# Pair attention over 33 fields: VectorE makes two chunks' high parts behind each product, ScalarE three chunks', column copies behind the lookups

## The chip, the core and the metric

The kernel runs on one core of a Trainium2 chip. The metric is the device time of one execution in microseconds, as the median of several runs. Beside it there is one profiled execution, from which every row below is taken.

## What is computed

For each of 1024 samples 33 embedding rows of 128 numbers are looked up. All 528 pairs of fields are multiplied, each product goes through a 128x128 layer with relu, the result is scored against the sample's own vector, and the softmax over the 528 scores weights the products. A small tower of three layers follows.

```python
e = jnp.stack([tbl_0[ids[:, 0]], ..., tbl_32[ids[:, 32]]], axis=1)          # 1024 x 33 x 128
row, col = np.triu_indices(33, k=1)                                          # 528 pairs
inner = e[:, row] * e[:, col]
fm = relu(einsum('bpd,ad->bpa', inner, attn_W) + attn_b)
scores = einsum('ba,bpa->bp', gnn_feature, fm)
attn = softmax(scores, axis=1)
attn_output = einsum('bp,bpd->bd', attn, inner) * 100.0
z = concatenate([gnn_feature, attn_output], axis=1)
h = concatenate([z, gnn_feature], axis=1)
y = relu(relu(h @ W_top1 + b_top1) @ W_top2 + b_top2) @ W_top3
```

## The kernel before, in words

Work goes in 256 **sets** of 4 samples. Four sets make a **block** (64 of them), 32 sets (8 blocks) make a **tile** of 128 samples. Each engine has its program written out by hand, and semaphores join them; rings of three buffers (x, high, low, fm) tie set s to set s-3.

A set's pair products are x, 128 partitions by 2112 columns, that is six chunks of 352. The layer's product is needed in full fp32. The first chunk (PLAIN) is multiplied as fp32 (L697). The other five (1760 columns, SPLIT) are split into a high and a low part and take three fast passes each (L687, L688, L689). high is minus x rounded (`high = -x` in type fp32r); low is `x + high`.

Who makes what, for set s:

- VectorE: `product(s)` (L409, 2112 columns). `end_high(s)` (L416) makes high of the last chunk, 352 columns. `remainder(s)` (L423) makes low of the first `by_dve(s)` columns: 1056 where the set is one of the first eight of its tile, 1232 in the other 24.
- ScalarE: `make_high(s)` (L565) makes high of the first 1408 columns (BY_ACT). `relu` (L557) empties PSUM, twice in each set.
- DMAs make the rest of low, 704 or 528 columns: SyncE's queue copies x to low (`copy_end`, L258) as soon as the product is there, and GpSimd's queue adds high to it (`end_remainder`, L335). The adding DMA waits for the copy, for end_high and for make_high, since its columns reach into ScalarE's.
- GpSimd also issues one indirect lookup in each set (`gather_set`, L304, nine sets ahead) and once in each block clears and copies the columns of `gnn_col` that the scores are multiplied with (`set_columns`, L326 and L327).
- TensorE: `main_a(s)` is the plain chunk and the first two split chunks; `main_b(s)` the other three, and waits for the adding DMA ahead of its second chunk. With every even set e come `side` (once in a block: transposes of the next block's fields, L769, and the weighted sums of an earlier tile, L755) and the scores of sets e-2 and e-1 (L739).

The product of set s waits until `main_a(s-3)` is done; `end_high(s)`, `make_high(s)`, `remainder(s)` and `copy_end(s)` wait for `main_b(s-3)`. VectorE's order for a pair of sets e, e+1 is: product(e+2), end_high(e+2), remainder(e+1), at a block's start the sums of `side_sums` (L431, L436), at a tile's start `softmax_max` (L452, L455), product(e+3), remainder(e+2), `softmax_scale` (L462), end_high(e+3), and at two later pairs of a tile `softmax_turn` (L470).

Of the kernel before, what the change touches and what calls it, by code (L numbers as in the profile page):

```python
# [10 lines left out]
def dlrm_tower_kernel(nc, gnn_t, ids_cols, table_base, table, w_top1, b_top1, w_top2, b_top2, w_top3, attn_w_t,  # L11
# [16 lines left out]
    SETS = BATCH // GROUPS  # L28
    TILES = BATCH // P
    TSETS = P // GROUPS  # L30
# [10 lines left out]
    CHUNK = HALF // 3  # L41
    PLAIN = CHUNK
    SPLIT = 2 * HALF - PLAIN
    BY_ACT = SPLIT - CHUNK
    X_RING, SPLIT_RING, FM_RING = 3, 3, 3
    FIELD_RING, EMB_RING, EMB_SEMS = 12, 13, 4
    WHOLE = 2
# [12 lines left out]
    with ExitStack() as ctx:  # L60
# [159 lines left out]
        def split(s):  # L220

            return s - WHOLE + 1

        def by_dve(s):

            return SPLIT - 2 * CHUNK + (CHUNK // 2 if s % TSETS >= 2 * BSETS else 0)

        def split_uses(s):

            return len(range(WHOLE + (s - WHOLE) % SPLIT_RING, s + 1, SPLIT_RING))  # L230
# [12 lines left out]
        @block.sync  # L243
        def _(sp):
            sp.dma_start(ids_raw, ids_cols).then_inc(index_loaded, 16)
            sp.dma_start(attn_w[:, :], attn_w_t).then_inc(consts_loaded, 16)
            sp.dma_start(attn_bias[:, :], attn_b).then_inc(consts_loaded, 16)

            for v in range(BSETS):
                sp.wait_ge(first_gathered[v], 16)  # L250
            sp.dma_start(gnn[:, :], gnn_t).then_inc(gnn_loaded, 16)

            def copy_end(s):

                sp.wait_ge(product_ready, formed(s))
                if s >= SPLIT_RING + WHOLE:
                    sp.wait_ge(main_done, 2 * (s - SPLIT_RING) + 2)
                sp.dma_start(low[:, s % SPLIT_RING, by_dve(s):SPLIT].bitcast(fp32),  # L258
                             x[:, s % X_RING, PLAIN + by_dve(s):2 * HALF]).then_inc(end_copied[s % SPLIT_RING], 16)

            def fill_diag(T, part):

                sp.wait_ge(weights_turned, 2 * (T + 1))
                wait(sp, final_filled, TBLOCKS * T + 2 * (part - 1))
                for g in range(GROUPS):
                    q, at = slice(TSETS * g, TSETS * (g + 1)), DIAG_PART * (part % 2)
                    sp.dma_start(diag[q, at:at + DIAG_PART, g, :],
                                 normed_t[q, DIAG_PART * part:DIAG_PART * (part + 1), :]).then_inc(
                                     diag_filled[part % 2], 16)

            w1_parts, w2_parts = w_top1.rearrange("(k p) n -> k p n", p=P), w_top2.rearrange("(k p) n -> k p n", p=P)

            def load_tower(part):

                if part < 3:
                    sp.dma_start(w1[:, part, :], w1_parts[part]).then_inc(tower_loaded, 16)
                elif part < TOWER_PARTS - 3:
                    sp.dma_start(w2[:, part - 3, :], w2_parts[part - 3]).then_inc(tower_loaded, 16)
                else:
                    to, source = ((w3, w_top3), (b1, b_top1), (b2, b_top2))[part - TOWER_PARTS + 3]  # L280
                    sp.dma_start(to[:, :], source).then_inc(tower_loaded, 16)

            for s in range(WHOLE, SETS):
                copy_end(s)
                T, t = s // TSETS - 1, s % TSETS
                if T < 0 and 0 <= s - FIRST_LOAD < TOWER_PARTS:
                    load_tower(s - FIRST_LOAD)
                if T >= 0 and t == 7:
                    fill_diag(T, 0)
                elif T >= 0 and t > DIAG_PART and t % DIAG_PART == 1:  # L290
                    fill_diag(T, t // DIAG_PART)
            flat = out.rearrange("b o -> o b")
            sp.wait_ge(layer_copied, TOWER_JOBS.index(lanes[0]) + 1)
            for g in range(GROUPS):
                sp.dma_start(flat[:, LANE * g:LANE * (g + 1)], result[TSETS * g:TSETS * g + 1, :]).then_inc(stored, 16)
            sp.wait_ge(layer_copied, len(TOWER_JOBS))
            sp.dma_start(flat[:, BATCH - P:BATCH], last_result[:, :]).then_inc(stored, 16)
            sp.wait_ge(stored, 16 * (GROUPS + 1))

        @block.gpsimd  # L300
        def _(pool):
# [28 lines left out]
            def end_remainder(s):  # L330

                pool.wait_ge(end_copied[s % SPLIT_RING], 16 * split_uses(s))
                pool.wait_ge(end_high_made, split(s))
                pool.wait_ge(high_made, split(s))
                nc.gpsimd.dma_start(out=low[:, s % SPLIT_RING, by_dve(s):SPLIT].bitcast(fp32),  # L335
                                    in_=high[:, s % SPLIT_RING, by_dve(s):SPLIT].bitcast(fp32),
                                    accum_op=ALU.add).then_inc(end_made[s % SPLIT_RING], 16)

            nc.gpsimd.memset(ident[:, :], 0.0).then_inc(ident_zeroed, 1)
# [13 lines left out]
            set_columns(0)  # L353
            for s in range(WHOLE, SETS):
                end_remainder(s)
                if (s + 2) % BSETS == 0 and s + 2 < SETS:
                    set_columns((s + 2) // BSETS)

                for ahead in (2 * s + 4, 2 * s + 5) if 2 * s + 5 <= s + AHEAD else (s + AHEAD,):
                    n = ahead // BSETS  # L360
                    if n < BLOCKS:

                        wait(pool, final_filled, n - EMB_RING + 1)
                        gather_set(ahead, gathered[n % EMB_SEMS])
                if s % TSETS == 2 * BSETS and s // TSETS + 1 < TILES:
                    gather_last(s // TSETS + 1)
                if s == 3 * BSETS:
# [7 lines left out]
        def _(dve):  # L375
# [36 lines left out]
            def end_high(s):  # L412
                if s >= SPLIT_RING + WHOLE:
                    dve.wait_ge(main_done, 2 * (s - SPLIT_RING) + 2)
                dve.wait_ge(product_ready, formed(s))
                nc.vector.tensor_scalar(high[:, s % SPLIT_RING, BY_ACT:SPLIT], x[:, s % X_RING, PLAIN + BY_ACT:2 * HALF],  # L416
                                        -1.0, None, ALU.mult).then_inc(end_high_made, 1)

            def remainder(s):
                dve.wait_ge(high_made, split(s))  # L420
                if s >= SPLIT_RING + WHOLE:
                    dve.wait_ge(main_done, 2 * (s - SPLIT_RING) + 2)
                nc.vector.tensor_tensor(low[:, s % SPLIT_RING, 0:by_dve(s)], x[:, s % X_RING, PLAIN:PLAIN + by_dve(s)],  # L423
                                        high[:, s % SPLIT_RING, 0:by_dve(s)].bitcast(fp32), ALU.add).then_inc(
                                            low_made, 1)

            def final(n, banks):
# [62 lines left out]
            for e in range(0, SETS, 2):  # L490
# [10 lines left out]
                    softmax_max(T - 1)  # L501
                if e + 3 < SETS:
                    product(e + 3)
                if e + 2 < SETS:
                    remainder(e + 2)
                if t == 0 and T >= 1:
                    softmax_scale(T - 1)
                if e + 3 < SETS:
                    end_high(e + 3)
                if e == 0:  # L510
                    remainder(3)
                if t in (2, 4) and T >= 1:
# [22 lines left out]
        def _(act):  # L535
# [25 lines left out]
            def make_high(s):  # L561
                act.wait_ge(product_ready, formed(s))
                if s >= SPLIT_RING + WHOLE:
                    act.wait_ge(main_done, 2 * (s - SPLIT_RING) + 2)
                nc.scalar.activation(high[:, s % SPLIT_RING, 0:BY_ACT], x[:, s % X_RING, PLAIN:PLAIN + BY_ACT],  # L565
                                     ACT.Copy, scale=-1.0).then_inc(high_made, 1)

            def copy_side(m):
# [59 lines left out]
            for e in range(0, SETS, 2):  # L628
# [18 lines left out]
                if t == 2 and T >= 1:  # L647
                    normalize(T - 1, 2)
                    normalize(T - 1, 3)
                relu("A", e + 1)  # L650
                if e == 0:
                    make_high(2)
                if t == 0 and T >= 1:
                    normalize(T - 1, 0)
            relu("B", SETS - 1)
# [249 lines left out]
```

## Time and profile before

| | us |
|---|---|
| median of 3 runs | 1210.14 (1206.3 to 1211.63) |
| profiled execution | 1209.88, of which the span of the trace is 1208.1 |
| TensorE busy (matmuls) | 1189.6 |
| VectorE busy | 1122.0 |
| ScalarE busy | 987.1 |
| GpSimd busy | 822.7 |

The profiled execution is an ordinary one, 0.3 us under the median. The granted TensorE clock is full over the whole span. TensorE's busy time counts overlapping ends of pipelined matmuls, so 98% doesn't mean that it never waits. VectorE's instructions overlap at their ends too, so the distance between two starts is less than the duration.

### The profile page before, as it was taken

Reading aid. Unit: us, or ns where it says so; the run is one execution under the profiler, and the core shown is the slowest. Engines: PE = TensorE matmul, PEld = TensorE weight load, DVE = VectorE, ACT = ScalarE, POOL = GpSimd, SP = SyncE. Lnnn points to the kernel's source line nnn. Section 1 sums busy time; section 2 is a strip of 40 time slices with the busy share of each in tenths; the row PEclk is TensorE's granted clock in tenths of the full one; section 3 lists DMA queues with packets and bytes.
Section 4 is the critical chain, followed back from the end, with each engine's and each line's share of the span. In section 5 each row is a group of like instructions: output and inputs, shape, how many; then the busy total and the mean of one; then the engine's idle time right before and its main releaser. Section 6 shows DMA issues by size and latency. Waiting matters only on the chain.

```text
span 1208.1 us, 24664 instructions
## 1 busy us (share of the span) xinstructions
PE 1189.6 (98%) x9378; PEld 946.1 (78%) x9378; DVE 1122.0 (93%) x952; ACT 987.1 (82%) x1049; POOL 822.7 (68%) x654
## 2 busy tenths in 40 slices
PE   8999999999999999999999999999999999999999
PEld 6777777787788887887777887787877877788866
DVE  6899999999999999999999999999999999999953
ACT  5888898888888888788878889788888888888864
POOL 8877868676687675877668776877767677577300
PEclk9999999999999999999999999999999999999999
DMA  4667576565765667565666566665576565766520
GB/s 110 167 159 166 136 173 158 141 143 144 167 159 140 138 163 167 135 149 142 157 161 147 131 146 172 148 149 139 137 179 148 135 145 144 172 147 144 135 46 1
DMA packets 114350, 173.26 MB, mean 143 GB/s; under 512 B 43701, under 2 KB 44474, under 8 KB 114234
## 3 DMA queue, kind: packets, MB, share of 16 engines
q0 software_dynamic: 45024, 91.59, 40.0%
q1 hardware_dynamic: 69066, 80.11, 19.7%
q8 instruction: 75, 1.23, 0.4%
q14 instruction: 41, 0.34, 0.1%
q10 hardware_dynamic: 144, 0.00, 0.0%
HBM read 19.34 MB, written 0.00 MB: 16 GB/s over the span
## 4 chain that ended last, share of the span: by engine, by line
PE 74%; DMA 7%; issue 6%; POOL 5%; ACT 4%; DVE 3%; SPq 0%; DVEq 0%; POOLq 0%; ACTq 0%
PE main_psum L687 15%; PE scores_psum L739 15%; PE main_psum L689 13%; PE main_psum L688 13%; PE main_psum L697 10%; DMA low<-high 6%; PE main_psum L755 4%; POOL emb L304 3%; PE main_psum L836 2%; ACT high L565 2%; PE main_psum L769 2%; DVE x L409 2%; POOL low L335 1%; DMA low<-x 1%; ACT fm L557 1%
## 5 line engine op out<-in xcount | busy, mean ns | idle before, releaser
L557 ACT ACTIVATE fm<-main_psum,attn_bias 128x1056 f32<-128x1056 f32 x512 | 583.6, 1140 | 181.2 <-PE main_psum L689 178.9
L409 DVE TENSOR_TENSOR x<-fields 128x2112 f32<-128x2112 f32 (+1 forms) x257 | 601.2, 2340 | 2.2 <-ACT fields L581 1.9
L304 POOL DMA_INDIRECT emb<-table,index x256 | 516.8, 2019 | 67.9 <-issue 58.7
L687 PE MATMUL main_psum<-high,minus_w_high 128*128 128x352 f32 x1270 | 495.1, 390 | 12.7 <-DMA low<-high 8.9
L335 POOL DMA_DIRECT2D low<-high x254 | 238.8, 940 | 265.3 <-ACT high L565 205.6
L689 PE MATMUL main_psum<-low,attn_w_high 128*128 128x352 f32 x1270 | 412.3, 325 | 0.0
L688 PE MATMUL main_psum<-high,minus_w_low 128*128 128x352 f32 x1270 | 411.7, 324 | 0.0
L423 DVE TENSOR_TENSOR low<-x,high 128x1232 fp32r<-128x1232 f32 (+1 forms) x254 | 354.0, 1394 | 30.8 <-ACT high L565 27.2
L565 ACT ACTIVATE high<-x 128x1408 fp32r<-128x1408 f32 x254 | 349.9, 1377 | 2.4 <-DVE x L409 2.4
L687 PEld LDWEIGHTS main_psum<-high,minus_w_high 128*128 128x128 f32 x1270 | 239.5, 189 | 105.8 <-issue 29.3
L688 PEld LDWEIGHTS main_psum<-high,minus_w_low 128*128 128x128 f32 x1270 | 239.6, 189 | 26.2
L739 PE MATMUL scores_psum<-fm,gnn_col 128*32 128x264 f32 x4096 | 254.4, 389 | 0.0
L689 PEld LDWEIGHTS main_psum<-low,attn_w_high 128*128 128x128 f32 x1270 | 239.1, 188 | 0.0
L697 PE MATMUL main_psum<-x,attn_w 128*128 128x352 f32 x520 | 204.6, 476 | 0.1
L739 PEld LDWEIGHTS scores_psum<-fm,gnn_col 128*32 128x32 f32 x4096 | 120.4, 110 | 93.2 <-issue 14.6
L416 DVE TENSOR_SCALAR high<-x 128x352 fp32r<-128x352 f32 x254 | 96.9, 381 | 13.8 <-DVE x L409 0.5
L697 PEld LDWEIGHTS main_psum<-x,attn_w 128*128 128x128 f32 x520 | 86.3, 189 | 13.2 <-ACT fm L557 0.4
L327 POOL COPY gnn_col<-gnn 128x16 f32<-128x16 f32 x64 | 71.5, 1116 | 0.0
L755 PE MATMUL main_psum<-diag,emb 128*128 128x132 f32 x480 | 64.2, 277 | 0.2 <-ACT fm L557 0.2
L755 PEld LDWEIGHTS main_psum<-diag,emb 128*128 128x128 f32 x480 | 59.0, 191 | 2.0 <-issue 1.5
L431 DVE TENSOR_TENSOR weighted<-main_psum,fields 128x528 f32<-128x528 f32 x60 | 42.1, 701 | 18.4 <-PE main_psum L755 18.3
L436 DVE TENSOR_REDUCE attn_out<-weighted 128x16 f32<-128x528 f32 x64 | 45.0, 703 | 2.2
(69 smaller groups left out, 365.1 us busy)
## 6 DMA issues: line engine op xcount, KB each, us to landing
low<-x SPq DMA_DIRECT2D x192, 264.0 KB
low<-high POOLq DMA_DIRECT2D x192, 264.0 KB
low<-x SPq DMA_DIRECT2D x62, 352.0 KB
low<-high POOLq DMA_DIRECT2D x62, 352.0 KB
emb<-table,index POOLq DMA_INDIRECT x256, 2.6
diag<-normed_t SPq DMA_DIRECT2D x112, 33.0 KB
w<-w_top SPq DMA_DIRECT2D x3, 256.0 KB, 3.8
gnn<-gnn_t SPq DMA_DIRECT2D x1, 512.0 KB, 3.5
```

Source lines behind the costliest of these rows:

```text
L304: nc.gpsimd.indirect_dma_start(out=emb[:, n % EMB_RING, v, :], out_offset=None, in_=table, in_offset=bass.IndirectOffsetOnAxis(ap=index[:, ...
L335: nc.gpsimd.dma_start(out=low[:, s % SPLIT_RING, by_dve(s):SPLIT].bitcast(fp32), in_=high[:, s % SPLIT_RING, by_dve(s):SPLIT].bitcast(fp32 ...
L409: nc.vector.tensor_tensor(to.rearrange("p (g k i) -> p g k i", g=rows, k=SHIFTS), left, right, ALU.mult).then_inc(product_ready, 1)
L423: nc.vector.tensor_tensor(low[:, s % SPLIT_RING, 0:by_dve(s)], x[:, s % X_RING, PLAIN:PLAIN + by_dve(s)], high[:, s % SPLIT_RING, 0:by_dve ...
L557: nc.scalar.activation(fm[:, s % FM_RING, HALF * part:HALF * (part + 1)].rearrange("p (c n) -> p c n", c=3), main_psum[:, at:at + 3, 0:CHU ...
L565: nc.scalar.activation(high[:, s % SPLIT_RING, 0:BY_ACT], x[:, s % X_RING, PLAIN:PLAIN + BY_ACT], ACT.Copy, scale=-1.0).then_inc(high_made, 1)
L687: nc.tensor.matmul(to, minus_w_high[:, :], h, start=True, stop=False)
L688: nc.tensor.matmul(to, minus_w_low[:, :], h, start=False, stop=False)
L689: return nc.tensor.matmul(to, attn_w_high[:, :], l, start=False, stop=True)
L697: last = nc.tensor.matmul(main_psum[:, at + c, 0:CHUNK], attn_w[:, :], x[:, s % X_RING, CHUNK * c:CHUNK * (c + 1)], start=True, stop=True)
L739: last = nc.tensor.matmul(scores_psum[TSETS * g:TSETS * (g + 1), c, 0:BANKED], gnn_col[:, n % 2, v, g, :], fm[:, s % FM_RING, cols], start ...
L755: last = nc.tensor.matmul(banks[:, v // 2, at:at + MOVING], emb[:, n % EMB_RING, v, :], diag[:, t % DIAG_RING, :, :].rearrange("p g i -> p ...
```

## The change

`BY_DVE = 1056` takes the place of `BY_ACT = 1408` and of the function `by_dve(s)`. ScalarE's make_high writes 1056 columns where it wrote 1408. VectorE's end_high writes 704 columns where it wrote 352, and stands right behind the product in odd sets too. VectorE's remainder takes 1056 columns in every set. The two DMAs take 704 columns in every set. The adding DMA no longer waits for make_high. `set_columns` stands behind the lookup. At the very start of ScalarE's program make_high(2) goes ahead of relu("A", 1).

```diff
-    BY_ACT = SPLIT - CHUNK
+    BY_DVE = SPLIT - 2 * CHUNK
...
-        def by_dve(s):
-
-            return SPLIT - 2 * CHUNK + (CHUNK // 2 if s % TSETS >= 2 * BSETS else 0)
-
...
-                sp.dma_start(low[:, s % SPLIT_RING, by_dve(s):SPLIT].bitcast(fp32),
-                             x[:, s % X_RING, PLAIN + by_dve(s):2 * HALF]).then_inc(end_copied[s % SPLIT_RING], 16)
+                sp.dma_start(low[:, s % SPLIT_RING, BY_DVE:SPLIT].bitcast(fp32),
+                             x[:, s % X_RING, PLAIN + BY_DVE:2 * HALF]).then_inc(end_copied[s % SPLIT_RING], 16)
...
                 pool.wait_ge(end_high_made, split(s))
-                pool.wait_ge(high_made, split(s))
-                nc.gpsimd.dma_start(out=low[:, s % SPLIT_RING, by_dve(s):SPLIT].bitcast(fp32),
-                                    in_=high[:, s % SPLIT_RING, by_dve(s):SPLIT].bitcast(fp32),
+                nc.gpsimd.dma_start(out=low[:, s % SPLIT_RING, BY_DVE:SPLIT].bitcast(fp32),
+                                    in_=high[:, s % SPLIT_RING, BY_DVE:SPLIT].bitcast(fp32),
                                     accum_op=ALU.add).then_inc(end_made[s % SPLIT_RING], 16)
...
                 end_remainder(s)
-                if (s + 2) % BSETS == 0 and s + 2 < SETS:
-                    set_columns((s + 2) // BSETS)
...
                         gather_set(ahead, gathered[n % EMB_SEMS])
+                if (s + 2) % BSETS == 0 and s + 2 < SETS:
+                    set_columns((s + 2) // BSETS)
...
-                nc.vector.tensor_scalar(high[:, s % SPLIT_RING, BY_ACT:SPLIT], x[:, s % X_RING, PLAIN + BY_ACT:2 * HALF],
+                nc.vector.tensor_scalar(high[:, s % SPLIT_RING, BY_DVE:SPLIT], x[:, s % X_RING, PLAIN + BY_DVE:2 * HALF],
                                         -1.0, None, ALU.mult).then_inc(end_high_made, 1)
...
-                nc.vector.tensor_tensor(low[:, s % SPLIT_RING, 0:by_dve(s)], x[:, s % X_RING, PLAIN:PLAIN + by_dve(s)],
-                                        high[:, s % SPLIT_RING, 0:by_dve(s)].bitcast(fp32), ALU.add).then_inc(
+                nc.vector.tensor_tensor(low[:, s % SPLIT_RING, 0:BY_DVE], x[:, s % X_RING, PLAIN:PLAIN + BY_DVE],
+                                        high[:, s % SPLIT_RING, 0:BY_DVE].bitcast(fp32), ALU.add).then_inc(
                                             low_made, 1)
...
                     product(e + 3)
+                    end_high(e + 3)
                 if e + 2 < SETS:
                     remainder(e + 2)
                 if t == 0 and T >= 1:
                     softmax_scale(T - 1)
-                if e + 3 < SETS:
-                    end_high(e + 3)
...
-                nc.scalar.activation(high[:, s % SPLIT_RING, 0:BY_ACT], x[:, s % X_RING, PLAIN:PLAIN + BY_ACT],
+                nc.scalar.activation(high[:, s % SPLIT_RING, 0:BY_DVE], x[:, s % X_RING, PLAIN:PLAIN + BY_DVE],
                                      ACT.Copy, scale=-1.0).then_inc(high_made, 1)
...
-                relu("A", e + 1)
                 if e == 0:
                     make_high(2)
+                relu("A", e + 1)
```

On VectorE, in a block late in its tile, the program before has these rows, from the product of an even set through the sums of the block and on to the next even set (line numbers are those of each kernel; L409, L416 and L423 are product, end_high and remainder):

```order
L409 TENSOR_TENSOR x<-fields 128x2112
L416 TENSOR_SCALAR high<-x 128x352
L423 TENSOR_TENSOR low<-x,high 128x1232
L431 TENSOR_TENSOR weighted<-main_psum,fields 128x528
L436 TENSOR_REDUCE attn_out<-weighted 128x16
L409 TENSOR_TENSOR x<-fields 128x2112
L423 TENSOR_TENSOR low<-x,high 128x1232
L416 TENSOR_SCALAR high<-x 128x352
L409 TENSOR_TENSOR x<-fields 128x2112
```

The changed program has, from the same product (its L404, L411 and L418 are product, end_high and remainder; L426 and L431 are the sums):

```order
L404 TENSOR_TENSOR x<-fields 128x2112
L411 TENSOR_SCALAR high<-x 128x704
L418 TENSOR_TENSOR low<-x,high 128x1056
L426 TENSOR_TENSOR weighted<-main_psum,fields 128x528
L431 TENSOR_REDUCE attn_out<-weighted 128x16
L404 TENSOR_TENSOR x<-fields 128x2112
L411 TENSOR_SCALAR high<-x 128x704
L418 TENSOR_TENSOR low<-x,high 128x1056
L404 TENSOR_TENSOR x<-fields 128x2112
```

The odd set's end_high moved ahead of the even set's remainder, and the sizes changed: 352 more columns of high, 176 fewer of low.

On GpSimd the program before has, about a block's change in the first tile (L335 is the adding DMA, L304 the lookup, L326 and L327 the columns):

```order
L335 DMA low<-high 128x704
L326 MEMSET gnn_col 128x4x4
L327 COPY gnn_col<-gnn 128x4x4
L304 DMA emb<-table,index 128x128
L335 DMA low<-high 128x704
```

The changed program has there (L330, L300, L322 and L323 in the same order of names):

```order
L330 DMA low<-high 128x704
L300 DMA emb<-table,index 128x128
L322 MEMSET gnn_col 128x4x4
L323 COPY gnn_col<-gnn 128x4x4
L330 DMA low<-high 128x704
```

The lookup moved ahead of the two column instructions.

## Rows read from the trace of the kernel before

**Rows 1.** Page, part 1: busy us, share of the span, instructions.
```profile
PE 1189.6 (98%) x9378; PEld 946.1 (78%) x9378; DVE 1122.0 (93%) x952; ACT 987.1 (82%) x1049; POOL 822.7 (68%) x654
```

**Rows 2.** Waits: engine line <- waited for: us in total, times, longest.
```profile
POOL low L335 <- ACT high L565: 205.6, 103, 6.0
POOL low L335 <- DMA low<-x: 28.5, 14, 4.1
PE main_psum L687 <- DMA low<-high: 8.9, 15, 1.4
```

**Rows 3.** Timeline, TensorE: each block's transposes (start us, us, what).
```profile
32.57 0.63 PE L769 MATMUL main_psum<-ident,emb 128*128 128x128 f32 x4
...
192.74 0.60 PE L769 MATMUL main_psum<-ident,emb 128*128 128x128 f32 x4
...
318.64 0.60 PE L769 MATMUL main_psum<-ident,emb 128*128 128x128 f32 x4
336.48 0.60 PE L769 MATMUL main_psum<-ident,emb 128*128 128x128 f32 x4
...
1130.60 0.60 PE L769 MATMUL main_psum<-ident,emb 128*128 128x128 f32 x4
```

**Rows 4.** Chain that ended last: start us, us of a block's weighted sums.
```profile
608.03 0.90 PE main_psum L755 x8
```

**Rows 5.** Groups by form: busy us, mean ns | idle before, releasers.
```profile
L565 ACT ACTIVATE high<-x 128x1408 fp32r<-128x1408 f32 x254 | 349.9, 1377 | 2.4 <-DVE x L409 2.4
L423 DVE TENSOR_TENSOR low<-x,high 128x1232 fp32r<-128x1232 f32 x192 | 276.2, 1439 | 21.6 <-ACT high L565 17.9
L416 DVE TENSOR_SCALAR high<-x 128x352 fp32r<-128x352 f32 x254 | 96.9, 381 | 13.8 <-DVE x L409 0.5 <-PE main_psum L689 0.2
L423 DVE TENSOR_TENSOR low<-x,high 128x1056 fp32r<-128x1056 f32 x62 | 77.8, 1254 | 9.3 <-ACT high L565 9.3
L517 DVE TENSOR_SCALAR w<-w 128x512 f32<-128x512 f32 x1 | 0.4, 419 | 0.0
```

**Rows 6.** Timeline, VectorE, late in a tile: start us, us, what, idle before.
```profile
559.58 2.35 DVE L409 TENSOR_TENSOR x<-fields 128x2112 f32<-128x2112 f32 x1
562.03 0.34 DVE L416 TENSOR_SCALAR high<-x 128x352 fp32r<-128x352 f32 x1
562.59 1.44 DVE L423 TENSOR_TENSOR low<-x,high 128x1232 fp32r<-128x1232 f32 x1 [0.21 <-ACT high L565]
563.95 2.35 DVE L409 TENSOR_TENSOR x<-fields 128x2112 f32<-128x2112 f32 x1
566.22 1.44 DVE L423 TENSOR_TENSOR low<-x,high 128x1232 fp32r<-128x1232 f32 x1
567.57 0.48 DVE L416 TENSOR_SCALAR high<-x 128x352 fp32r<-128x352 f32 x1
```

**Rows 7.** Timeline, GpSimd, the adding DMA's issue beside the last row.
```profile
567.17 1.00 POOL L335 DMA_DIRECT2D low<-high  x1
```

**Rows 8.** Timeline, VectorE, about a tile's start.
```profile
589.88 0.70 DVE L431 TENSOR_TENSOR weighted<-main_psum,fields 128x528 f32<-128x528 f32 x1
...
591.23 0.70 DVE L452 TENSOR_REDUCE neg_max<-scores_psum 128x1 f32<-128x528 f32 x1
...
592.14 2.36 DVE L409 TENSOR_TENSOR x<-fields 128x2112 f32<-128x2112 f32 x1
...
603.49 0.34 DVE L416 TENSOR_SCALAR high<-x 128x352 fp32r<-128x352 f32 x1
603.74 1.14 DVE L470 STREAM_TRANSPOSE normed_t<-normed 128x544 f32<-128x544 f32 x1
604.73 2.34 DVE L409 TENSOR_TENSOR x<-fields 128x2112 f32<-128x2112 f32 x1
```

**Rows 9.** Timeline, GpSimd and TensorE, the same tile's start.
```profile
599.43 0.91 POOL L335 DMA_DIRECT2D low<-high  x1 [2.84 <-ACT high L565]
...
604.80 0.43 PE L687 MATMUL main_psum<-high,minus_w_high 128*128 128x352 f32 x1 [1.43 <-DMA low<-high]
```

## The prediction, made before the changed kernel ran

> **What bounds the kernel now.** I read the busy shares first, then the waits, then the block starts on TensorE, and last VectorE's own sequence. The busy shares [rows 1] put TensorE at 98% and VectorE at 93%, ScalarE at 82%: two engines are near the bound, and the change takes work from the third. The floor comes from the block starts [rows 3]: two neighbouring ones late in a tile are 336.48 - 318.64 = 17.84 us apart. Before 192.74 us no weighted sums are made; they are 0.90 us of a block [rows 4], so the floor there is 16.94. From 32.57 to 192.74 there are 9 blocks: 160.2 us against 9 x 16.94 = 152.5, a loss of 7.7. From 192.74 to 1130.60 there are 52: 937.9 against 52 x 17.84 = 927.7, a loss of 10.2. So a change that leaves TensorE's work alone can win at most 17.9 us and a little at the start. The second stretch has six tile starts; if its loss lies there, it is 1.7 us for each.
>
> What the losses wait for is seen in the waits [rows 2]: TensorE stood 8.9 us in 15 waits for the adding DMA, and that DMA's issue stood 205.6 us in 103 waits for ScalarE's high, but only 28.5 in 14 for the copy. One case in full [rows 9]: the issue at 599.43 had waited 2.84 us for ScalarE, and TensorE got its columns at 604.80 after standing for 1.43. This is the wait that the change removes.
>
> **The change, part by part.** VectorE first, by distances between starts [rows 6]. A product is followed by end_high, which needs it, after 562.03 - 559.58 = 2.45, and by something that doesn't after 566.22 - 563.95 = 2.27. A remainder of 1232 columns takes 567.57 - 566.22 = 1.35; the shorter form is 1439 - 1254 = 185 ns less [rows 5], so 1.17. End_high of 352 columns takes 603.74 - 603.49 = 0.25 and the block's sums 591.23 - 589.88 = 1.35 [rows 8].
>
> - End_high of 704 columns is not in the trace. The same kind of instruction takes 419 ns at 512 columns [rows 5] and 0.34 us at 352 [rows 6], 0.5 ns a column, so 0.25 + 0.17 = 0.42. The other bound is VectorE's two-input rate, 185 ns for 176 columns, 1.05 ns a column: 0.25 + 0.37 = 0.62. I take 0.42, since the row at 512 is the same instruction.
> - In odd sets end_high now follows its product, so that product costs 2.45 and not 2.27.
> - A set then costs 2.45 + 0.42 + 1.17 = 4.04. Before it was 4.05 for even and 3.87 for odd sets late in a tile. A block: 4 x 4.04 + 1.35 = 17.5, before 17.2, against TensorE's 17.84.
> - In the first two blocks of a tile the remainder was short already, so they were 17.2 - 4 x 0.185 = 16.45 each. A tile start adds 592.14 - 591.23 = 0.91 for the maximum and twice 604.73 - 603.74 = 0.99 for the turns [rows 8], 2.9 together. Both blocks: before 32.9 + 2.9 = 35.8, which is just TensorE's 35.7; now 35.0 + 2.9 = 37.9, short by 2.2.
> - Collisions: end_high took 0.48 and not 0.34 where it began 0.40 us into an issue of the adding DMA [rows 6, 7]. Over all sets its mean is 381 ns [rows 5], 0.04 above the usual 0.34. I keep 0.04 for each set: a block is 17.67, a tile start short by 2.5.
>
> So late blocks stay with TensorE with 0.17 us to spare, and the six of a tile win back 1.0 us of lead for VectorE, which the next tile start uses up: 2.5 - 1.0 = 1.5 us of stall at each. Six of them make 9.0 where 10.2 was lost: **-1.2 us**. In effect a tile is VectorE's now, about 144.2 us, where it was TensorE's with waits for ScalarE and the DMA, 8 x 937.9 / 52 = 144.3.
>
> ScalarE: 352 of 1408 columns of a 1377 ns instruction go [rows 5], between 0 and 0.34 us a set. It has 18% idle time [rows 1], so the direct worth is nil. What it gates comes earlier: the remainder waited 0.21 for it in one late row [rows 6] and 17.9 + 9.3 us over all [rows 5]; the longer end_high in front of that remainder fills the same time.
>
> The adding DMA now waits for the copy and for end_high alone, two to three microseconds earlier in a case such as [rows 9], and GpSimd has the time (68% busy [rows 1]). Its 704 columns are the size that the first eight sets of each tile have already, and the 5.4 us from issue to use in [rows 9] are with that size. I put the larger transfers in the other sets at nothing, covered by the earlier issue; if the earlier issue failed them, the price would be that row's 1.43 us a case.
>
> In the first stretch there are no weighted sums: VectorE needs 4 x 4.08 = 16.3 of TensorE's 16.94. Of its 7.7 us one tile start is 1.7, the rest 6.0. VectorE has slack for this to shrink, but part hangs on relu and on clears done once. Between 0 and 6 I take **-1.2 us**. The column copies behind the lookup cost nothing on either side: GpSimd's work is the same and scores need them a block later. The swap at ScalarE's start: nothing, since VectorE makes the third product and its end_high before the first remainder.
>
> Sum: 1209.9 (the profiled execution, 0.3 under the median of 1210.1) - 1.2 - 1.2 = **1207.5**, which is 0.2% less.
>
> **Rivals.** What this kernel's measurement can tell from no change is about 0.5%, 6 us: faster is under 1204, slower over 1216.
>
> - *The stalls go altogether.* If VectorE can gain a lead of 2 us, not 1, in the late blocks (without collisions 6 x 0.33 = 2.0), a tile start is short by 2.2 - 2.0 = 0.2, and the six cost 1.2 and not 9.0: -9. With the first stretch's DMA waits gone too it is about 1198 to 1202, call it 1200. For it: the removed wait is behind the 8.9 us of [rows 2]. Against it: a product may not start until main_a(s-3) is done, which caps any lead, and 37.9 against 35.7 is a sum of instructions, not a wait. Chance 0.23.
> - *VectorE becomes the bound everywhere by collisions* (slower). End_high is longer and comes after every product; if each one meets GpSimd and pays the 0.14 us of [rows 6, 7], a block is 17.5 + 0.56 = 18.07 and a tile 8 x 18.07 + 2.9 = 147.5, that is 3.2 more than now, 21 over 6.5 tiles: 1231. It decides from 0.08 us a set, where the slack of 0.33 a block is gone. For it: the mean excess is 0.04 already, and the adding DMA is now issued at a fixed distance behind each product. Against it: only this phase of the issue costs, and the next end_high is a whole set (4.04) behind the product that starts the copy. The Trainium skill, SBUF — State Buffer, "Who interferes with whom", says that a VectorE instruction in a 2-port mode and one of GpSimd take the shared pair for the whole instruction and the later one fully blocks; by that an end_high could stand for all of an issue. The trace has 0.14 us, not the issue's 1.00 [rows 6, 7]. Chance 0.15.
> - *End_high runs at the two-input rate*: 0.20 more a set, a block 18.3, a tile 149.4, about +33 us: 1243. The 419 ns speak against it. Chance 0.03.
> - *Coupling*: the even set's remainder stands 0.42 + 0.18 = 0.6 us later in VectorE's order, behind an end_high that waits for main_b. If VectorE keeps no lead in late blocks, a tile start costs the whole 2.5 and each stretch loses as now: 6 x 2.5 = 15 for 10.2 and nothing won in the first, 1215; with collisions 1217 to 1220. Chance 0.05 for over 1216.
> - My forecast, VectorE and TensorE near balance, within 0.5%: 0.54.
>
> Range: 1199 to 1219 takes in the first rival and the lower end of the slower ones, and leaves the collision case above 0.1 us a set and the slow end_high out. Faster 0.25 (the first rival and the edge of the forecast), same 0.53, slower 0.22.
>
> **What would show it.** End_high's form of 704 columns near 0.51 us of duration; VectorE's busy time up by some 8 us (254 x 0.17 - 192 x 0.185); GpSimd's waits for ScalarE gone and replaced by waits for the copy; TensorE's waits for the adding DMA near nothing, and in their place waits for VectorE's remainder, at tile starts. Late blocks still 17.84 apart; if they are more, the collision rival holds. If tile starts lose nothing, VectorE's lead was larger than I give it. I am wrong too if the larger copies land so late that the issue comes no earlier than now.

## The result, and the profile after

The changed kernel takes 1223.43 us (median of 4 runs, 1222.56 to 1223.95), the kernel before 1210.56 in the same comparison. The ratio is 1.0120, 95% interval 1.0106 to 1.0133: **slower by 1.2%, about 13 to 14 us** (12.9 between the medians, 14.5 by the ratio). The forecast was 1207.5 and its range ended at 1219. The profiled execution took 1223.6 us, its span is 1221.8.

The busy shares of the changed kernel, against [rows 1]: TensorE's 98% is unchanged, VectorE has 13.1 us more, ScalarE 72 us less, GpSimd 89 us less.

```profile
PE 1196.3 (98%) x9378; PEld 945.1 (77%) x9378; DVE 1135.1 (93%) x952; ACT 915.1 (75%) x1049; POOL 733.8 (60%) x654
```

The page's part on the DMA queues, changed kernel (queue, kind: packets, MB, share of 16 engines). The first is the queue of GpSimd, the second that of SyncE:

```profile
DMA packets 114350, 207.86 MB, mean 170 GB/s; under 512 B 43701, under 2 KB 44474, under 8 KB 114234
q0 software_dynamic: 45024, 108.89, 46.5%
q1 hardware_dynamic: 69066, 97.41, 23.7%
```

and the same of the kernel before:

```profile
DMA packets 114350, 173.26 MB, mean 143 GB/s; under 512 B 43701, under 2 KB 44474, under 8 KB 114234
q0 software_dynamic: 45024, 91.59, 40.0%
q1 hardware_dynamic: 69066, 80.11, 19.7%
```

Both queues together went from 59.7% to 70.2% of the DMA engines' time. The prediction priced the larger transfers without either of these shares.

The waits of the changed kernel (engine line <- waited for: us, times, longest), against [rows 2]. L681 is the first split pass on TensorE, L330 the adding DMA, L418 the remainder, L411 end_high; PEld is the weight load in front of the pass, whose idle time shows a wait more fully than the matmul's:

```profile
POOL low L330 <- DMA low<-x: 288.4, 133, 6.2
POOL low L330 <- DVE high L411: 42.4, 11, 5.3
PEld main_psum L681 <- DMA low<-high: 20.0, 30, 1.8
PEld main_psum L681 <- DVE low L418: 18.2, 30, 1.9
DVE low L418 <- ACT high L559: 13.9, 22, 2.8
PE main_psum L681 <- DMA low<-high: 11.5, 19, 1.5
PE main_psum L681 <- DVE low L418: 6.8, 12, 1.3
```

and the two PEld rows of the kernel before:

```profile
PEld main_psum L687 <- DMA low<-high: 16.0, 25, 1.7
PEld main_psum L687 <- DVE low L423: 4.3, 5, 2.0
```

The adding DMA is no longer held by ScalarE, as the change meant, but by the copy. TensorE's wait for it did not go (16.0 to 20.0), and a wait for VectorE's remainder came (4.3 to 18.2).

Where: the timeline of TensorE, changed kernel, at the start of the fifth tile (start us, us, what, idle before), with the block's transposes (L763) as markers. It answers to [rows 3] and [rows 9]:

```profile
594.94 0.60 PE L763 MATMUL main_psum<-ident,emb 128*128 128x128 f32 x4
613.21 0.60 PE L763 MATMUL main_psum<-ident,emb 128*128 128x128 f32 x4
622.38 0.43 PE L681 MATMUL main_psum<-high,minus_w_high 128*128 128x352 f32 x1 [0.39 <-DVE low L418]
631.52 0.43 PE L681 MATMUL main_psum<-high,minus_w_high 128*128 128x352 f32 x1 [0.62 <-DVE low L418]
632.59 0.60 PE L763 MATMUL main_psum<-ident,emb 128*128 128x128 f32 x4
648.95 0.43 PE L681 MATMUL main_psum<-high,minus_w_high 128*128 128x352 f32 x1 [0.99 <-DMA low<-high]
651.58 0.60 PE L763 MATMUL main_psum<-ident,emb 128*128 128x128 f32 x4
669.43 0.60 PE L763 MATMUL main_psum<-ident,emb 128*128 128x128 f32 x4
```

The first three blocks take 18.3, 19.4 and 19.0 us, together 3.1 over three times 17.84; the fourth is back at 17.85. The two waits for the remainder are at the tile's sets 6 and 8, the one for the DMA at set 11. From the third tile to the seventh these three blocks lose 3.1 to 4.3 us.

Two more markers give the sums:

```profile
34.63 0.63 PE L763 MATMUL main_psum<-ident,emb 128*128 128x128 f32 x4
191.27 0.60 PE L763 MATMUL main_psum<-ident,emb 128*128 128x128 f32 x4
1144.14 0.60 PE L763 MATMUL main_psum<-ident,emb 128*128 128x128 f32 x4
```

The first 9 blocks took 156.6 us for 160.2 before, 3.5 less. The other 52 took 952.9 for 937.9, 15.0 more. Ahead of the first marker 2.1 us were lost (the last section), and the rest is the same to 0.2.

Where each wait stands is seen best if TensorE's starts are taken one by one. For each kind of step I took the distance from the start before it, less the usual one of that kind, and summed the excess over the trace. The sums of the profiled executions, in us:

| step on TensorE | before | changed |
|---|---|---|
| second chunk of main_a (needs the remainder) | 3.7 | 14.3 |
| second chunk of main_b (needs the adding DMA) | 13.5 | 16.7 |
| first chunk of main_b (needs an emptied PSUM slot) | 3.6 | 2.2 |

These three give +12.4 of the span's +13.7. Of the changed kernel's 14.3, 12.0 are in the second and third blocks of tiles 2 to 8; of the 16.7, 9.1 are in the third.

### The profile page after: what moved, and what is told of

It reads as the page before. It is cut to its first block, busy times and chain, and to the rows that moved or that the text cites. A ratio compares the mean times of both kernels' runs of the same rounds, so it can differ in the third digit from the quotient of the medians.

```text
span 1221.8 us, 24664 instructions
## 1 busy us (share of the span) xinstructions
PE 1196.3 (98%) x9378; PEld 945.1 (77%) x9378; DVE 1135.1 (93%) x952; ACT 915.1 (75%) x1049; POOL 733.8 (60%) x654
## 4 chain that ended last, share of the span: by engine, by line
PE 59%; DVE 14%; DMA 10%; POOL 8%; issue 5%; ACT 2%; SPq 1%; DVEq 0%; ACTq 0%; POOLq 0%
PE scores_psum L733 13%; PE main_psum L681 12%; PE main_psum L683 10%; PE main_psum L682 10%; PE main_psum L691 8%; DVE x L404 8%; DMA low<-high 7%; POOL emb L300 5%; DVE low L418 4%; DMA low<-x 4%; PE main_psum L749 3%; PE main_psum L830 2%; POOL low L330 2%; PE main_psum L763 1%; SPq L263 1%
## 5 line engine op out<-in xcount | busy, mean ns | idle before, releaser
L404 DVE TENSOR_TENSOR x<-fields 128x2112 f32<-128x2112 f32 (+1 forms) x257 | 601.5, 2341 | 3.4 <-ACT fields L575 3.1
L681 PE MATMUL main_psum<-high,minus_w_high 128*128 128x352 f32 x1270 | 492.6, 388 | 19.1 <-DMA low<-high 11.5
L300 POOL DMA_INDIRECT emb<-table,index x256 | 415.6, 1623 | 77.9 <-issue 77.3
L330 POOL DMA_DIRECT2D low<-high x254 | 241.2, 950 | 356.0 <-DMA low<-x 288.4
L681 PEld LDWEIGHTS main_psum<-high,minus_w_high 128*128 128x128 f32 x1270 | 239.2, 188 | 120.1 <-issue 33.6
L418 DVE TENSOR_TENSOR low<-x,high 128x1056 fp32r<-128x1056 f32 x254 | 318.0, 1252 | 14.3 <-ACT high L559 13.9
L559 ACT ACTIVATE high<-x 128x1056 fp32r<-128x1056 f32 x254 | 275.1, 1083 | 7.7 <-DVE x L404 7.7
L411 DVE TENSOR_SCALAR high<-x 128x704 fp32r<-128x704 f32 x254 | 138.7, 546 | 27.9 <-DVE x L404 0.9
L691 PEld LDWEIGHTS main_psum<-x,attn_w 128*128 128x128 f32 x520 | 86.4, 188 | 13.5 <-ACT fm L551 2.2
L323 POOL COPY gnn_col<-gnn 128x16 f32<-128x16 f32 x64 | 63.2, 987 | 0.0
L426 DVE TENSOR_TENSOR weighted<-main_psum,fields 128x528 f32<-128x528 f32 x60 | 42.1, 701 | 18.8 <-PE main_psum L749 18.7
L431 DVE TENSOR_REDUCE attn_out<-weighted 128x16 f32<-128x528 f32 x64 | 45.0, 703 | 2.2
```

The costliest lines, as they stand in the source:

```text
L300: nc.gpsimd.indirect_dma_start(out=emb[:, n % EMB_RING, v, :], out_offset=None, in_=table, in_offset=bass.IndirectOffsetOnAxis(ap=index[:, ...
L330: nc.gpsimd.dma_start(out=low[:, s % SPLIT_RING, BY_DVE:SPLIT].bitcast(fp32), in_=high[:, s % SPLIT_RING, BY_DVE:SPLIT].bitcast(fp32), acc ...
L404: nc.vector.tensor_tensor(to.rearrange("p (g k i) -> p g k i", g=rows, k=SHIFTS), left, right, ALU.mult).then_inc(product_ready, 1)
L418: nc.vector.tensor_tensor(low[:, s % SPLIT_RING, 0:BY_DVE], x[:, s % X_RING, PLAIN:PLAIN + BY_DVE], high[:, s % SPLIT_RING, 0:BY_DVE].bitc ...
L559: nc.scalar.activation(high[:, s % SPLIT_RING, 0:BY_DVE], x[:, s % X_RING, PLAIN:PLAIN + BY_DVE], ACT.Copy, scale=-1.0).then_inc(high_made, 1)
L681: nc.tensor.matmul(to, minus_w_high[:, :], h, start=True, stop=False)
```

## The experiments

Each was compared with the kernel before on the same chip. The ratio is given against the kernel before; the changed kernel's is 1.0120, and 0.1% is 1.2 us. Line numbers in rows are each kernel's own. A gain against the changed kernel is a difference of two such ratios; from their intervals I estimate it uncertain by some 0.2%, 2.5 us. Experiments 2, 3, 6 and 7 leave out part of the result: columns that nobody makes keep older values. The letters of the theories are explained in the expectations.

**1. The order alone, undone in the changed kernel.**

```diff
                     product(e + 3)
-                    end_high(e + 3)
                 if e + 2 < SETS:
                     remainder(e + 2)
                 if t == 0 and T >= 1:
                     softmax_scale(T - 1)
+                if e + 3 < SETS:
+                    end_high(e + 3)
```

> The changed kernel with the odd set's end_high back behind the even set's remainder (and behind softmax_scale); sizes, DMAs and GpSimd's order stay changed. Theory V (VectorE is short at tile starts and keeps no lead, so main_a waits for the remainder, 14.3 us in all): the even remainder comes about 0.6 us earlier and an odd product costs 2.27 and not 2.45, so the waits in main_a fall from 14 to 4 us or less, and the time to about 1214. Theory D (the larger transfers land late, main_b waits 16.7 us): those waits stay or grow by 1 or 2 us since the odd adding DMA is issued 1.2 us later, and the time is 1223 to 1225.

Measured: 1216.78 us, ratio 1.0065 (1.0048 to 1.0082), 0.55% or 6.7 us better than the changed kernel. Its waits:

```profile
PEld main_psum L682 <- DMA low<-high: 21.5, 30, 1.9
PEld main_psum L682 <- DVE low L418: 5.2, 11, 1.3
```

The waits for the remainder fell from 18.2 to 5.2 (by the table's measure 14.3 to 3.8), those for the DMA stayed. Theory V is right as far as it goes, but it is not all: the kernel is still slower than before.

**2. The size of the DMAs alone, undone in the changed kernel.**

```diff
+        def from_dma(s):
+
+            return BY_DVE + (CHUNK // 2 if s % TSETS >= 2 * BSETS else 0)
...
-                sp.dma_start(low[:, s % SPLIT_RING, BY_DVE:SPLIT].bitcast(fp32),
-                             x[:, s % X_RING, PLAIN + BY_DVE:2 * HALF])
+                sp.dma_start(low[:, s % SPLIT_RING, from_dma(s):SPLIT].bitcast(fp32),
+                             x[:, s % X_RING, PLAIN + from_dma(s):2 * HALF])
```

and the same two bounds in the adding DMA.

> The changed kernel, but the two DMAs move 528 columns and not 704 in the last 24 sets of each tile, as before; nobody makes the other 176 columns of low there (they keep the values of an earlier set), so part of the result is left out. Theory D: the waits in main_b fall from 16.7 to below 9 us, those in main_a stay at 14, and the time is about 1215. Theory V: the waits in main_a stay, and those in main_b are only the echo of a late TensorE, so the time moves by under 3 us, 1221 or more.

Measured: 1214.10 us, ratio 1.0042 (1.0026 to 1.0059), 0.78% or 9.4 us better than the changed kernel. Its waits:

```profile
PEld main_psum L685 <- DVE low L422: 19.0, 32, 1.9
PEld main_psum L685 <- DMA low<-high: 8.3, 13, 1.8
```

The mirror image of experiment 1: the waits for the DMA fell from 20.0 to 8.3, those for the remainder stayed. So there are two causes. The size of the transfers comes out larger, 9.4 us to 6.7, but the two intervals overlap.

**3. The length of end_high alone, undone in the changed kernel.**

```diff
+                at = BY_DVE if s < 2 * BSETS else SPLIT - CHUNK
-                nc.vector.tensor_scalar(high[:, s % SPLIT_RING, BY_DVE:SPLIT], x[:, s % X_RING, PLAIN + BY_DVE:2 * HALF],
+                nc.vector.tensor_scalar(high[:, s % SPLIT_RING, at:SPLIT], x[:, s % X_RING, PLAIN + at:2 * HALF],
```

> The changed kernel, but from the ninth set on VectorE makes high of 352 columns and not of 704 behind each product; nobody makes the other 352 there (they keep the values of an earlier set), so part of the result is left out. Order and DMAs stay changed. Theory V: 0.18 us a set less on VectorE, a tile start is short by 1.4 us less, the waits in main_a fall from 14 to 4 us or less, time about 1212. Theory D: the waits in main_b stay at 16 us and nothing else moves, 1222 or more.

Measured: 1214.13 us, ratio 1.0043 (1.0029 to 1.0058), 9.3 us better. Its waits:

```profile
PEld main_psum L682 <- DMA low<-high: 18.7, 27, 1.8
PEld main_psum L682 <- DVE low L419: 7.2, 12, 1.8
```

The same wait goes as in experiment 1. VectorE can be relieved either by 0.18 us less of end_high in each set or by the order.

**4. The column copies' place alone, undone in the changed kernel** (set_columns back ahead of the lookup).

> The changed kernel with the column copies back ahead of the lookup on GpSimd. Theories V and D: scores need the columns a block later and GpSimd is 60% busy, so nothing moves, 1222 to 1225. A third theory Q, that the copies now delay the next adding DMA or meet a longer end_high: 3 us or more faster, 1220 or less.

Measured: 1221.68 us, ratio 1.0095 (1.0077 to 1.0113). That is 0.25% under the changed kernel's 1.0120, and the two intervals overlap a little. If the place costs anything it is some 3 us or less. Theory Q is not shown. The swap at the start of ScalarE's program was not undone by itself in the changed kernel.

**5. The order alone, done in the kernel before.** The diff of experiment 1 with its signs turned, on the kernel before.

> The kernel before with one part of the change: the odd set's end_high (352 columns) right behind its product, ahead of the even set's remainder. Theory V from e1_order (order was worth 6.6 us in the changed kernel): the even remainder comes 0.43 us later and an odd product costs 0.18 us more; in the first two blocks of a tile VectorE is then at 36.5 us against TensorE's 35.7, so 1 to 3 us slower than before in all, with waits in main_a at the tiles' sets 6 and 8. If the order costs only together with the long end_high: no difference.

Measured: 1214.47 us, ratio 1.0061 (1.0038 to 1.0084), slower by 4.9 us in the medians and 7.4 in the ratio: more than I expected. The profiled execution's span is 1211.5, 3.4 more than before; in it the excess at main_a rose by 1.8, at main_b's first chunk by 2.1, and at its second it fell by 1.2. So the order costs by itself too, partly through other waits than the remainder's.

**6. High and DMA sizes both undone** (the diffs of 2 and 3).

> The changed kernel with both reliefs of e2_dma528 and e3_high352: from the ninth set on high of 352 columns behind each product, and DMAs of 528 columns in the last 24 sets of each tile; those columns that nobody makes keep older values, so part of the result is left out. If the two causes (VectorE short at tile starts, larger transfers) are separate and add up, the gains of 9.3 us each add: 1223.4 - 18.6 = 1205, with waits in main_a under 5 us and in main_b about 6. If one is the echo of the other, the sum is less: 1210 or more.

Measured: 1206.30 us, ratio 0.9982 (0.9969 to 0.9995). The sum of the two single gains would have been 1.0120 - 0.0078 - 0.0077 = 0.9965, the measurement 0.0017 above it. They nearly add up: two causes, hardly an echo of each other. The waits did not fall quite as far as expected; TensorE's weight loads still wait 10.6 us for the DMA and 8.8 for the remainder.

**7. Order and DMA sizes both undone** (the diffs of 1 and 2).

> The changed kernel with e1_order's order and e2_dma528's DMA sizes (176 columns of low are made by nobody in the last 24 sets of a tile, so part of the result is left out). If order and size are separate causes that add up: 1223.4 - 6.6 - 9.3 = 1207.5, main_a waits under 5 us and main_b waits under 10. If less: 1211 or more.

Measured: 1208.02 us, ratio 0.9996 (0.9980 to 1.0012), where the sum of the single gains says 0.9987. They add up within the interval. Its waits:

```profile
PEld main_psum L686 <- DMA low<-high: 12.8, 17, 1.7
PEld main_psum L686 <- DVE low L422: 5.0, 11, 1.3
```

**8. The diag copies moved away from the place where main_b waits.**

```diff
-                elif T >= 0 and t > DIAG_PART and t % DIAG_PART == 1:
+                elif T >= 0 and t > DIAG_PART and t % DIAG_PART == 4:
```

> The changed kernel with the diag copies of parts 1 to 3 issued on SyncE's queue three sets later in the tile (sets 12, 20 and 28 in place of 9, 17 and 25); everything else is as changed. The waits in main_b lie at the tile's sets 8 to 11 (9.1 of 16 us). If they come from the diag copies of part 1 that hold up SyncE's queue and share the DMA engines there (theory S): those 9 us fall to 4 or less, time 1218. If they come from the size of the split transfers alone (theory D): they stay or move to sets 12 to 15, time 1222 to 1225.

Measured: 1225.35 us, ratio 1.0133 (1.0112 to 1.0153), no better. The excess in the third block was 11.9 for 9.1. Theory S falls for the copies that were moved. Why the waits for the DMA gather in the third block is not settled by it. It is not that VectorE's products are latest there: from a product's end to the start of its main_b there are 8.9 to 11.2 us in the third block and 8.1 to 10.6 in the second, as means over tiles 2 to 8 of the changed kernel. The third block has two things ahead of it that the later ones have not. One is the first part of the diag copies, issued behind set 7, which this experiment left in place: set 8's copy starts 1.1 us after its product's end, 0.6 before. The other is one more lookup on GpSimd (L308, for the next tile), behind set 8 and in front of set 9's adding DMA:

```profile
632.70 1.88 POOL L308 DMA_INDIRECT last_emb<-table,index  x1 [0.30 <-issue]
634.56 1.02 POOL L330 DMA_DIRECT2D low<-high  x1
```

In set 9 the adding DMA is issued 3.5 us after its copy has landed, and in the third block 1.9 on average, for 0.4 in the second and 0.9 in the fourth. TensorE's waits there are at sets 9 and 11. With the old DMA sizes (experiment 2) both are still there and 2.1 us of the 9.1 remain, so they do not do it without the size; no run moves them, and their part is not shown.

**9. ScalarE's wait put back in the changed kernel** (one line: the adding DMA waits for `high_made` again).

> The changed kernel with the adding DMA waiting for ScalarE's high again, as before (nothing else). It tells what the removed wait is worth with the changed sizes. Theory G (the early issue is worth what before's waits in main_b suggested, up to 8.9 us): 4 to 9 us slower than the changed kernel, 1228 or more, waits in main_b up by as much. Theory C (the issue is now held by the copy, 2.6 to 3.3 us behind the product, so ScalarE's part is late only in a few sets): within 3 us of the changed kernel, 1222 to 1226.

Measured: 1233.91 us, ratio 1.0207 (1.0188 to 1.0225), 0.87% or 10.5 us slower than the changed kernel. Theory G holds, a little beyond its 4 to 9 us, and theory C falls. Its waits:

```profile
POOL low L331 <- DVE high L412: 160.6, 48, 5.4
POOL low L331 <- ACT high L560: 72.3, 60, 6.3
PEld main_psum L682 <- DMA low<-high: 37.2, 50, 1.9
PEld main_psum L682 <- DVE low L419: 15.8, 28, 1.8
```

The removed wait is worth 10.5 us at the changed sizes: TensorE's waits for the DMA are 37.2 with it and 20.0 without. The change paid for what it won.

**10. The changed split in the first tile alone,** where 3.5 us had been won; order and sizes of before from the second tile on.

```diff
+        def new(s):
+
+            return s < TSETS
+
+        def high_from(s):
+
+            return BY_DVE if new(s) else BY_ACT
+
+        def by_dve(s):
+
+            return BY_DVE + (CHUNK // 2 if s % TSETS >= 2 * BSETS and not new(s) else 0)
...
+                if not new(s):
+                    pool.wait_ge(high_made, split(s))
```

> Whole computation. The changed split (three chunks of high by ScalarE, two by VectorE right behind the product, 704 columns by DMA with no wait for ScalarE) in the first tile alone, where there are no weighted sums and no softmax; the split and order of before in tiles 2 to 8, column copies behind the lookups throughout. The changed kernel's first tile was 2.9 us shorter than before's. If that is all and the rest is as before: 3 us faster than before. If the column copies' place costs something with the old split: no gain.

Measured: 1208.44 us, ratio 0.9994 (0.9982 to 1.0005). With the column copies ahead of the lookup as before:

> Whole computation. e9_first_tile with the column copies ahead of the lookup as before, so that only the first tile's split is changed. The changed first tile was 2.9 us shorter, but e9_first_tile won 0.3 us in all. If the copies' place cost the rest: 2 us faster than before. If the first tile's gain is within what executions differ by: no difference, within 1 us of before.

Measured: 1208.45 us, ratio 1.0000 (0.9986 to 1.0013). No difference to before can be told in either. Both hold the swap at ScalarE's start too.

**11. The changed split also in the first eight sets of each tile, there in the old order.**

> Whole computation. As e9_first_tile, and the changed split also in the first eight sets of every later tile, but there in the old order on VectorE (the odd set's end_high behind the even set's remainder). Theory D: the adding DMA of these sets no longer waits for ScalarE, so before's waits in main_b there (5.4 of 13.5 us) fall to 2.5, a further 2 us faster than e9_first_tile, about 1205. Theory V: VectorE gets 8 x 0.18 = 1.4 us more in each tile's most crowded stretch and waits in main_a appear, 1 us a tile: 4 us slower than e9_first_tile.

Measured: 1211.12 us, ratio 1.0020 (1.0007 to 1.0033), slower than before by 2.4 us. Against the kernel of experiment 10 it is 2.7 us in the medians and 3.1 by the ratios. Theory V has the sign and most of its 4 us. No kernel that computes the whole result beat the kernel before by more than its interval.

## Why the prediction was wrong

**The bound and the floor** held. Late blocks are 17.84 to 17.85 us apart in the changed kernel too, and what changed is what TensorE loses beside that floor.

**VectorE's prices** held. End_high of 704 columns:

```profile
L411 DVE TENSOR_SCALAR high<-x 128x704 fp32r<-128x704 f32 x254 | 138.7, 546 | 27.9 <-DVE x L404 0.9
```

Here is a stretch of VectorE's timeline at a tile's start, answering to [rows 6] and [rows 8]:

```profile
603.49 2.34 DVE L404 TENSOR_TENSOR x<-fields 128x2112 f32<-128x2112 f32 x1
605.94 0.53 DVE L411 TENSOR_SCALAR high<-x 128x704 fp32r<-128x704 f32 x1
606.42 1.26 DVE L418 TENSOR_TENSOR low<-x,high 128x1056 fp32r<-128x1056 f32 x1
607.59 2.35 DVE L404 TENSOR_TENSOR x<-fields 128x2112 f32<-128x2112 f32 x1
...
621.09 1.24 DVE L418 TENSOR_TENSOR low<-x,high 128x1056 fp32r<-128x1056 f32 x1
622.25 1.15 DVE L465 STREAM_TRANSPOSE normed_t<-normed 128x512 f32<-128x512 f32 x1
```

A set is 607.59 - 603.49 = 4.10 us where 4.04 and 0.04 for collisions were forecast, and no row here carries an idle time: VectorE is the bound in this stretch. The collision rival and the rival of the two-input rate are both wrong: a usual end_high is 0.53 us long, its mean 0.546. VectorE's busy time rose by 13.1 us where some 8 was forecast.

The 0.04 us for collisions in each set was read from a mean that three instructions of the first tile raise. Three of the 254 end_highs of before took 2.51, 2.89 and 0.85 us, each over a clear on GpSimd that is done once. One of them, kernel before:

```profile
68.96 2.51 DVE L416 TENSOR_SCALAR high<-x 128x352 fp32r<-128x352 f32 x1
69.72 1.55 POOL L368 MEMSET weights<- 128x1650 f32 x1
```

Without the three the mean is 0.361 and not 0.381, so half of the 0.04 was theirs.

**The sum for a tile start came out near; what it was set against did not.** I gave VectorE 1.0 us of lead from the late blocks and a stall of 1.5 us at each. The three blocks at a start lost 3.1 us in the tile shown. Part is the DMA's; the part at main_a is 12.0 us over seven starts, 1.7 each, near the 1.5. But before, that step had cost nothing after the first tile: in the first two blocks what was lost were waits for the DMA and for a PSUM slot, and I credited the whole 10.2 us of before as if the new stall took its place. Experiment 1 shows the piece that I had as the rival called coupling, at 0.05: the even set's remainder behind the odd set's end_high, with the odd product that this makes dearer, is worth 6.7 us, and in the kernel before 4.9 to 7.4 (experiment 5). That rival gave 1215 without collisions, with the whole 2.5 us lost at each start where 1.7 was measured; its mechanism deserved far more than 0.05.

**The step that failed most is "I put the larger transfers in the other sets at nothing, covered by the earlier issue."** Experiment 2 measures it at 9.4 us. The landings (the last of a DMA's 16 counts) show how, as means of the last 24 sets of tiles 2 to 8, in us:

| last 24 sets of a tile | before | changed | changed, 528 columns |
|---|---|---|---|
| copy, issue to landing | 2.74 | 3.40 | 2.92 |
| adding DMA issued, after the product's end | 5.04 | 4.46 | 3.75 |
| adding DMA, issue to landing | 3.62 | 4.50 | 3.72 |
| sum: end of product to low complete | 8.66 | 8.96 | 7.47 |

The wait for ScalarE was removed and the issue came earlier by 0.6 us, where the prediction had two to three microseconds from one case, but the copy that now holds it, and the adding DMA itself, each got longer by 0.7 to 0.9. Low is complete 0.3 us later than before. With the old sizes it would have been 1.2 earlier. In the tiles' first eight sets, whose size did not change, the sum fell from 9.28 to 8.15, which is the gain that I had expected everywhere. One case, from the chain of the changed kernel (start us, us, what):

```profile
639.18 3.20 DMA low<-x
642.68 6.22 DMA low<-high
```

This is the DMA for which TensorE stood at 648.95. The bound that I named for the transfers, 1.43 us a case, I priced at no case. My evidence was one row from a set that had the large size already; that showed that such a DMA takes 5.4 us to its use, not that the rest could afford it.

**The removed wait.** Put back at the changed sizes it costs 10.5 us (experiment 9), against the 8.9 that I read from TensorE's waits. What it is worth at the old DMA sizes no run tells by itself. Experiment 7 has the wait removed with the old order and the old DMA sizes and comes out level with before, at 0.9996; TensorE's weight loads wait 12.8 us for the DMA there, for 16.0 before. So the 8.9 are not won in full in that kernel, whose end_high is still 704 columns long.

The account of the change is then, from the experiments: the wait +10.5 us won; the larger transfers 9.4 lost; VectorE's part, by order or by length, 6.7 to 9.3 lost. These were each measured with the other parts in place, so they need not sum, and each is uncertain by some 2.5 us; they give 5.6 to 8.2 us slower where 13 to 14 were measured. The rest is not assigned: up to 3 us may be the column copies' place (experiment 4). In the profiled execution 2.1 us are lost at the start, which the other executions need not share (last section).

**The first stretch** was forecast at -1.2 and came out at -3.5. There VectorE has no sums and no softmax to do. But the trace of before has in this stretch the end_highs of 2.51 and 2.89 us, and the changed kernel's has none over 0.81, so part of the 3.5 may be chance. As experiment 10 shows, that gain is not there in the medians when it is made alone.

**The Trainium skill's rule** on the shared port pair (SBUF — State Buffer, "Who interferes with whom"), which I had weighed for the collision rival, would have made end_high stand for a whole issue of the adding DMA. Of the changed kernel's 254 the longest is 0.81 us against a median of 0.53, and the mean is 0.02 above the median: less than 0.3 us at worst, where the rule would ask up to the 0.95 of a whole issue. 64 of the 254 overlap such an issue, so for these issues the measurement decides against a full block. Over the clears of the kernel before the trace agrees with the rule: the end_high shown above ended at 71.47 and the memset at 71.27.

## What to carry to other kernels

A wait that is removed is worth only what the next one leaves: before giving an engine's work to DMAs, here 176 columns of VectorE's remainder, sum the whole way from the input's end to the last landing at the new size, with the queues' busy shares as they will be, and not only the issue's time. Where an engine is within a few per cent of the bound, the order of its instructions can count much like their sum, here 6.7 us for the order and 9.3 for the length: ask which one TensorE waits for, and what now stands in front of it.

## What the runs showed of the hardware

In the profiled execution of the changed kernel the granted TensorE clock fell at the start. The windows (us, then busy of PE, PEld, DVE, ACT, POOL, then the granted clock, DMA share, GB/s), changed kernel:

```profile
20.00:24.00 4.00, 2.37 (x14) 1.78 (x18) 1.51 (x2) 1.74 (x3) 3.69 (x4) 0.78 0.47 125
24.00:28.00 4.00, 4.00 (x33) 1.70 (x34) 2.96 (x3) 1.57 (x4) 3.70 (x4) 0.50 0.49 95
28.00:32.00 4.00, 4.00 (x21) 3.61 (x21) 3.89 (x4) 2.03 (x3) 3.40 (x3) 0.87 0.91 242
```

and before:

```profile
24.00:28.00 4.00, 4.00 (x42) 2.99 (x35) 3.38 (x3) 1.57 (x4) 3.30 (x3) 1.00 0.69 133
```

Half is the lower of its two levels, 1.2 GHz. TensorE had stood 1.29 us for the remainder and 1.32 for a relu in front of it. Before, it had stood 1.42 and 1.20 at the same places and the clock stayed at 2.4 GHz. The first two sets' scores took 3.75 us and not 1.99, which is most of the 2.1 us lost ahead of the first marker. What decides it is not shown. In the profiled executions of experiments 4 and 6 the same two waits are 1.29 and 1.24, and 1.28 and 1.25 us, and the clock stayed at 2.4 GHz; in eight of the other ten it fell at some point between 20 and 38 us. The whole program's granted clock was 0.997 in the profiled execution of the changed kernel and 0.999 in its other three, which took 1222.56 to 1223.95 us, so the medians do not show a cost of this fall.
